# Two-layer recurrent and attention block: four pieces of work moved between VectorE, ScalarE and GpSimd in the second layer's projections

**Profile.** One profiled execution on the slowest core, in us unless ns is written; L12 is line 12 of the kernel. 1 busy time (PEld: TensorE's weight loads), 2 busy tenths in 40 slices (PEclk: granted clock), 3 DMA queues, 4 the chain that ended last, 5 costly groups with the idle time before them and its releaser, 6 DMA issues. The chain is left out here.

```text
span 2175.0 us, 54357 instructions
## 1 busy us (share of the span) xinstructions
PE 1996.0 (92%) x23334; PEld 1020.2 (47%) x23334; DVE 1712.5 (79%) x2284; ACT 1579.7 (73%) x1833; POOL 639.4 (29%) x399
## 2 busy tenths in 40 slices
PE   5999999999996888887789999999999999999987
PEld 2655655655654445544534333344343333444335
DVE  6867667667646999999768888888888888888877
ACT  5545545545545555555489999999999999999972
POOL 1644544544645667667400000000000000000008
PEclk9999999999998898999889999999999999999999
DMA  3000100100112355555632222222222222221229
GB/s 101 20 20 20 40 20 20 39 21 20 53 36 92 87 166 164 141 169 148 171 93 61 66 70 67 72 68 72 59 66 67 68 69 62 58 56 42 70 81 316
DMA packets 134959, 170.24 MB, mean 78 GB/s; under 512 B 14528, under 2 KB 106432, under 8 KB 134464
## 3 DMA queue, kind: packets, MB, share of 16 engines
q1 hardware_dynamic: 132688, 164.53, 26.2%
q10 hardware_dynamic: 2032, 2.24, 0.3%
HBM read 91.21 MB, written 75.50 MB: 77 GB/s over the span
## 5 line engine op out<-in xcount | busy, mean ns | idle before, releaser
L1658 ACT ACTIVATE c_probs<-c_ps_b 128x1536 f32<-128x1536 f32 x544 | 858.2, 1578 | 0.0
L1770 PE MATMUL c_ps_o<-c_probs,c_v 128*32 128x256 f32 (+3 forms) x6656 | 582.7, 453 | 3.9 <-DVE c_probs L1690 0.8
L1690 DVE TENSOR_SCALAR c_probs<-c_probs 128x2048 f32<-128x2048 f32 (+2 forms) x415 | 434.0, 1056 | 70.7 <-ACT c_probs L1658 68.7
L1750 PE MATMUL c_ps_a<-c_qk 24*128 24x256 f16 (+2 forms) x2688 | 445.1, 292 | 28.3 <-ACT c_probs L1657 16.1
L1750 PE MATMUL c_ps_b<-c_qk 24*128 24x256 f16 (+2 forms) x8064 | 453.9, 294 | 0.0
L1657 ACT ACTIVATE c_probs<-c_ps_a 128x512 f32<-128x512 f32 x544 | 390.0, 717 | 4.4 <-PE c_ps_b L1750 2.8
L1750 PEld LDWEIGHTS c_ps_a<-c_qk 24*128 24x128 f16 x2688 | 206.3, 92 | 376.5 <-ACT c_probs L1658 180.8
L1917 POOL TENSOR_TENSOR d_prod<-d_prod,d_x 128x1024 f32<-128x1024 f32 x8 | 26.2, 3289 | 1026.0 <-DVE d_prod L1905 1026.0
L1770 PEld LDWEIGHTS c_ps_o<-c_probs,c_v 128*32 128x32 f32 x6656 | 161.8, 108 | 246.2 <-issue 127.3
L258 POOL TENSOR_TENSOR a_hidh<-a_hid,a_hidh 128x512 f16<-128x512 f32 x128 | 170.1, 1347 | 233.7 <-ACT a_hidh L356 229.8
L1750 PEld LDWEIGHTS c_ps_b<-c_qk 24*128 24x128 f16 x8064 | 212.5, 93 | 0.5 <-issue 0.2
(11 more groups left out here) (245 smaller groups left out, 2941.5 us busy)
## 6 DMA issues: line engine op xcount, KB each, us to landing
c_qk<-qk_d SPq DMA_DIRECT2D x256, 96.0 KB
v_d<-b_val SPq DMA_DIRECT2D x16, 1024.0 KB
c_v<-v_d SPq DMA_DIRECT2D x64, 256.0 KB
rows<-in_x SPq DMA_DIRECT2D x16, 512.0 KB, 4.8
x_d<-rows_out SPq DMA_DIRECT2D x16, 512.0 KB, 3.2
rows<-x_d SPq DMA_DIRECT2D x16, 512.0 KB, 5.0
qk_d<-b_qc SPq DMA_DIRECT2D x64, 128.0 KB
qk_d<-b_kc SPq DMA_DIRECT2D x64, 128.0 KB
```

The source lines that it names most:

```text
L1658: nc.scalar.activation(probs[:, t % NPROB, PARTS[1]], ps_b[:, t % 2], ACT.Exp, scale=unscale).then_inc(exp_b_done, 1)
L1690: nc.vector.tensor_scalar(tile, tile, P_MAX, P_MIN, ALU.min, ALU.max).then_inc(clip_done, 1)
L1750: mm = nc.tensor.matmul(into, k[rows, hk, kt * P:(kt + 1) * P], tokens[rows, hq], start=(i == 0), stop=(i == len(TERMS) - 1), tile_positio ...
L1770: mm = nc.tensor.matmul(ps_o[j * VW:(j + 1) * VW, column:column + w], v[:, kt, j * VW:(j + 1) * VW], probs[:, step % NPROB, j, at:at + w], ...
```

**Old kernel.**

- median of three runs: 2174.83 us (2173.04 to 2175.99)
- profiled execution: 2176.74 us, span 2175.0 us
- TensorE busy, whole span: 1996.0 us (92%), mean granted clock 0.972
- VectorE / ScalarE / GpSimd busy, whole span: 1712.5 / 1579.7 / 639.4 us
- from 850 to 900 us, inside this stage: TensorE 42.33, VectorE 45.89, ScalarE 26.38, GpSimd 34.07 us busy of 50; granted clock 0.90

**Task.**

```python
xn = _layernorm(x, axis=-1)                 # (x - m) / sqrt(v + eps)
# attention operands
c_q = xn @ W_DQ;  Qc = c_q @ W_UQ;  Qr = rope(c_q @ W_QR)     # rope: x*cos + swapped x*sin
c_kv = xn @ W_DKV; Kc = c_kv @ W_UK; Kr = rope(xn @ W_KR); V = c_kv @ W_UV
# feed-forward branch; x_prev is xn one token earlier, zero at the start of a sequence
xr = mu_r * xn + (1.0 - mu_r) * x_prev
xk = mu_k * xn + (1.0 - mu_k) * x_prev
g = silu(sigmoid(xr @ W_r.T) * (square(relu(xk @ W_k.T)) @ W_v.T))
```

**Modification.** GpSimd adds q's rotary parts (VectorE did). ScalarE normalises, as x · rstd + shift with shift = -mean · rstd, which GpSimd works out in two more small operations (VectorE did, with subtract and multiply). The token mix becomes now · mu + prev · (1 - mu): ScalarE writes prev · (1 - mu) from PSUM, shifted by one token, one operation for each of two mixes and two channel halves, and VectorE adds the other term straight from PSUM. The float32 copy of the normalised input (ScalarE) and the difference (GpSimd) are no longer made. The input's low half is made by VectorE from PSUM (GpSimd did, from the copy). TensorE's product with W_KR moves behind the product with W_k, since it overwrites the PSUM tile that the mix now reads.

```diff
                 def rstd_of(n):
                     pool.wait_ge(mv_done, TPC * n + TPC)
+                    pool.wait_ge(xhat_done, TPC * n)
                     nc.gpsimd.tensor_tensor(var_eps[:], mv[:, :, 1], eps[:], ALU.add).then_inc(rstd_done, 1)
-                    pool.wait_ge(rstd_done, 2 * n + 1)
+                    nc.gpsimd.tensor_tensor(shift[:], zeros[:], mv[:, :, 0], ALU.subtract).then_inc(rstd_done, 1)
+                    pool.wait_ge(rstd_done, 4 * n + 2)
                     nc.gpsimd.tensor_tensor(rstd[:], var_eps[:], half[:], ALU.pow).then_inc(rstd_done, 1)
-                def diff_of(n, c, first=False):
...
-                    nc.gpsimd.tensor_tensor(diff[:], xn[:, c % 2, :, 1:CH + 1], xn[:, c % 2, :, 0:CH],
-                                            ALU.subtract).then_inc(diff_done, 1)
-                def xn_low_of(n, c):
-                    pool.wait_ge(xn_high, n + 1)
-                    nc.gpsimd.tensor_tensor(xn_half[:, 1], xn[:, c % 2, :, 1:CH + 1], xn_half[:, 0], ALU.subtract).then_inc(xn_low, 1)
+                    pool.wait_ge(rstd_done, 4 * n + 3)
+                    nc.gpsimd.tensor_tensor(shift[:], shift[:], rstd[:], ALU.mult).then_inc(rstd_done, 1)
...
@@ GpSimd, in each chunk
-                    if left >= 1:
-                        diff_of(n + 1, c + 1)
-                        xn_low_of(n + 1, c + 1)
+                    pool.wait_ge(qr_parts, 2 * n + 2)
+                    nc.gpsimd.tensor_tensor(q_cos[:], q_cos[:], q_sin[:], ALU.add).then_inc(qr_sum, 1)
...
@@ ScalarE
+                def normalise(n, c, first=False):
+                    act.wait_ge(rstd_done, 4 * n + 4)
+                    if not first:
+                        act.wait_ge(xt_done, n)
+                    for j in range(TPC):
+                        nc.scalar.activation(xhat[:, j, :], x[:, c % XS, j, :], ACT.Identity, bias=shift[:, j:j + 1],
+                                             scale=rstd[:, j:j + 1]).then_inc(xhat_done, 1)
                 def xn_of(n, c):
...
-                    nc.scalar.activation(xn[:, s, :, 0:1], before, ACT.Copy).then_inc(xn_done, 1)
-                    nc.scalar.activation(xn[:, s, :, 1:CH + 1], ps_t[:], ACT.Copy, scale=x_scale).then_inc(xn_done, 1)
                     nc.scalar.activation(xn_half[:, 0], ps_t[:], ACT.Copy, scale=x_scale).then_inc(xn_high, 1)
+                    act.wait_ge(mix_done, 2 * KT * n)
+                    nc.scalar.activation(edge[:, :, 0:1], before, ACT.Copy).then_inc(prev_done, 1)
...
+                    for i in (1, 0):
+                        for k in range(KT):
+                            nc.scalar.activation(prev[:, i, k, 1:CH + 1], ps_t[:, k, :], ACT.Copy,
+                                                 scale=mix_prev[:, i, k:k + 1]).then_inc(prev_done, 1)
...
@@ ScalarE, in each chunk: after mixed_high(n + 1) and latents_high(n + 1)
+                    if left >= 2:
+                        normalise(n + 2, c + 2)
...
@@ VectorE
-                def normalise(n, c, first=False):
...
-                        nc.vector.tensor_scalar(xhat[:, j, :], x[:, c % XS, j, :], mv[:, j, 0:1], rstd[:, j:j + 1],
-                                                ALU.subtract, ALU.mult).then_inc(xhat_done, 1)
+                def xn_low_of(n):
+                    dve.wait_ge(xn_high, n + 1)
+                    nc.vector.scalar_tensor_tensor(xn_half[:, 1], ps_t[:], scale[:, X:X + 1], xn_half[:, 0],
+                                                   ALU.mult, ALU.subtract).then_inc(xn_low, 1)
...
                 def mix(n, c, between=None, first=False):
-                    dve.wait_ge(diff_done, n + 1)
...
-                            nc.vector.scalar_tensor_tensor(t[:, k, :], diff[:, k, :], mixes[:, i, k:k + 1],
-                                                           xn[:, c % 2, k, 0:CH], ALU.mult, ALU.add).then_inc(mix_done, 1)
+                            dve.wait_ge(prev_done, PREVS * n + 1 + (KT + k + 1 if i == 0 else k + 1))
+                            nc.vector.scalar_tensor_tensor(t[:, k, :], ps_t[:, k, :], mix_now[:, i, k:k + 1],
+                                                           prev[:, i, k, 0:CH], ALU.mult, ALU.add).then_inc(mix_done, 1)
...
@@ VectorE, in each chunk
-                    dve.wait_ge(qr_parts, 3 * n + 2)
-                    nc.vector.tensor_tensor(q_cos[:], q_cos[:], q_sin[:], ALU.add).then_inc(qr_parts, 1)
...
                     if left >= 1:
-                        mix(n + 1, c + 1, aggregate if left >= 2 else None)
+                        xn_low_of(n + 1)
+                        mix(n + 1, c + 1, (lambda: aggregate(n + 2)) if left >= 2 else None)
                         xk_low_of(n + 1)
-                    if left >= 2:
-                        normalise(n + 2, c + 2)
...
@@ TensorE
-                    channels(ps_t[0:VW + D_R, 0, :], w_kr, xn_half, slice(None)).then_inc(kr_mm, 1)
                     pe.wait_ge(sig_done, n + 1)
                     pe.wait_ge(xk_low, n + 1)
                     pe.wait_ge(w_low, len(parts))
                     for m in range(KT):
                         mm = channels(ps_b[:, m, :], w_k, xk_half, slice(m * P, (m + 1) * P))
                     mm.then_inc(k_mm, 1)
+                    channels(ps_t[0:VW + D_R, 0, :], w_kr, xn_half, slice(None)).then_inc(kr_mm, 1)
```

More of the change, by code:

```diff
@@ L897, in layer1_projections @@
         half = sb("b_half", [P, TPC])
-        zero_col = sb("b_zero", [P, KT, 1])
+        zero_col = sb("b_zero", [P, 2 * KT, 1])
         stats = sb("b_stats", [P, TPC, 6])
@@ L902, in layer1_projections @@
         rstd = sb("b_rstd", [P, TPC])
+        shift = sb("b_shift", [P, TPC])
+        zeros = sb("b_zeros", [P, TPC])
         xhat = sb("b_xhat", [P, TPC, DIM])
-        xn = sb("b_xn", [P, 2, KT, CH + 1])
+        prev = sb("b_prev", [P, 2, KT, CH + 1])
+        PREVS = 2 * KT + 1
+        mix_now = sb("b_mix_now", [P, 2, KT])
+        mix_prev = sb("b_mix_prev", [P, 2, KT])
         xn_half = sb("b_xnh", [P, 2, KT, CH], F16)
-        diff = sb("b_diff", [P, KT, CH])
         x_r, x_k = (sb(f"b_x{n}", [P, KT, CH]) for n in "rk")
@@ L944, in layer1_projections @@
         xt_done = sem("b_xt_done")
-        xn_done = sem("b_xn_done")
+        prev_done = sem("b_prev_done")
         xn_high = sem("b_xn_high")
         xn_low = sem("b_xn_low")
-        diff_done = sem("b_diff_done")
         mix_done = sem("b_mix_done")
@@ L975, in layer1_projections @@
         qr_parts = sem("b_qr_parts")
+        qr_sum = sem("b_qr_sum")
         qr_high = sem("b_qr_high")
@@ L996, in layer1_projections @@
                   (raw_uk, WUK, flat(x_k)[:, 0:DIM]), (raw_uv, WUV, flat(x_k)[:, DIM:2 * DIM]),
-                  (raw_kr, WKR, x_r[:, :, 0:VW + D_R]), (mixes[:], X, diff[:, :, 0:KT]))
+                  (raw_kr, WKR, x_r[:, :, 0:VW + D_R]), (mixes[:], X, x_r[:, :, P:P + KT]))
         act_normed = ((raw_q, WQ, x_k[:, KT - 1, 0:QW]), (raw_r, WR, sig_r[:, 0:KT]), (raw_k, WK, sig_r[:, KT:2 * KT]), (raw_o, WO, relu[:, 0].rearrange("p (k n) -> p k n", k=KT)))
@@ L1079, in _ @@
                 pool.memset(eps[:], LN_EPS).then_inc(consts_set, 1)
-                pool.wait_ge(consts_set, 4)
+                pool.memset(zeros[:], 0.0).then_inc(consts_set, 1)
+                pool.wait_ge(consts_set, 5)
                 def rstd_of(n):
                     pool.wait_ge(mv_done, TPC * n + TPC)
+                    pool.wait_ge(xhat_done, TPC * n)
                     nc.gpsimd.tensor_tensor(var_eps[:], mv[:, :, 1], eps[:], ALU.add).then_inc(rstd_done, 1)
-                    pool.wait_ge(rstd_done, 2 * n + 1)
+                    nc.gpsimd.tensor_tensor(shift[:], zeros[:], mv[:, :, 0], ALU.subtract).then_inc(rstd_done, 1)
+                    pool.wait_ge(rstd_done, 4 * n + 2)
                     nc.gpsimd.tensor_tensor(rstd[:], var_eps[:], half[:], ALU.pow).then_inc(rstd_done, 1)
-                def diff_of(n, c, first=False):
-                    pool.wait_ge(xn_done, 2 * n + 2)
-                    if not first:
-                        pool.wait_ge(mix_done, 2 * KT * n)
-                    nc.gpsimd.tensor_tensor(diff[:], xn[:, c % 2, :, 1:CH + 1], xn[:, c % 2, :, 0:CH],
-                                            ALU.subtract).then_inc(diff_done, 1)
-                def xn_low_of(n, c):
-                    pool.wait_ge(xn_high, n + 1)
-                    nc.gpsimd.tensor_tensor(xn_half[:, 1], xn[:, c % 2, :, 1:CH + 1], xn_half[:, 0], ALU.subtract).then_inc(xn_low, 1)
+                    pool.wait_ge(rstd_done, 4 * n + 3)
+                    nc.gpsimd.tensor_tensor(shift[:], shift[:], rstd[:], ALU.mult).then_inc(rstd_done, 1)
                 def xr_low_of(n):
@@ L1105, in _ @@
                 pool.memset(val[:], 0.0).then_inc(consts_set, 1)
-                pool.wait_ge(consts_set, 5)
+                pool.wait_ge(consts_set, 6)
                 for s in range(2):
```

(55 more changed lines are left out.)

**Outcome.** Change in run time: -1.6%.

The changed kernel takes 2139.27 us (2137.13 to 2140.74) against 2174.76 us: a ratio of 0.9837, 95% interval 0.982 to 0.9854, or 35.5 us less. Its profiled span is 2137.2 us, against 2175.0 us.

A forecast was written before the change was run, and what follows sets the result against it. TensorE was taken as nearly full and held up by VectorE. About 2.0 us a chunk (1.6 and 0.4), 30 us over fifteen steady chunks, less 3 us in the first: 2175 - 30 + 3 = 2148 us, range 2132 to 2165.

The forecast's parts named there:

- the wait before the W_v product shrinks by the distance between VectorE's sum and ScalarE's later copy of k: Each chunk, before W_v: copy of k, behind four mix operations, ends near 868.0; k's low half starts 1.6 us earlier.
- the sum held VectorE for 4.2 us, and moving it frees that time: q's rotary sum on VectorE, 865.41 to 869.6: holds VectorE 4.21 us, delaying k's low half; the change takes it away.
- the term for the normalisation: TensorE's 0.9 us wait a chunk before the q products, behind VectorE's normalisation, mostly goes: another 0.4 us or so.
- the first chunk loses 3 us: First chunk: some 3 us lost, as normalisation waits for the scales and the input's low half for the weights'.
- the clock: TensorE: a higher granted clock, as it idles less, could add to the gain; no size given.
- The feared way to a slower kernel: ScalarE: eight new operations at 1.0 us each delay copies of k and q some 3 us; about 2190 us; slower: 0.07.

**Why the direction held, and which term was mis-sized.**

The forecast was 2148 us, 27 us faster; measured were 2139.27 us, 35.5 us faster, inside the range of 2132 to 2165 us. That the two lie this close is in part luck: the steady chunks gave back 45.8 us where 30 were forecast, and 6.3 us that the forecast had put at nothing were lost at the end of the stage.

**The main cause.** Before, the chunk of 23.53 us was set by a loop through VectorE and GpSimd, and two places of that loop are the gain: q's rotary sum on VectorE, which lasted 4.54 us on average because it was held until GpSimd had finished its run on SBUF, and VectorE's four normalising operations, 3.2 us with 0.9 us of waiting ahead. Both had to go for the whole gain. With the sum's wait removed alone (one operand left in PSUM, no work moved) the kernel took 2157.41 us; with the normalisation alone on ScalarE, 2178.66 us, no better than the 2175.08 us measured beside it (one of its ten executions, at a higher clock, took 2157.4 us); with both, and the old mix, 2128.67 us. With only one of them gone TensorE still waited in every chunk, about 3.0 us where the sum's wait was gone and 3.7 us where the normalisation was, and its work behind that wait ran in part at the 1.2 GHz level (granted clock down to 0.50) on the path that then set the chunk.

**Right: the wait before the W_v product shrinks by the distance between VectorE's sum and ScalarE's later copy of k.** Said were 1.6 us a chunk, with ScalarE's four mix operations as the new limit. Measured: the wait fell by 2.0 us, from 3.54 to 1.54, and k's low half now waits 2.59 us for ScalarE. By the chunk it was worth less than said: with the normalisation put back on VectorE this wait stayed at 1.54 us, and the chunk was 22.22 us, 1.31 less than before.

**Right in effect, wrong in its reason: the sum held VectorE for 4.2 us, and moving it frees that time.** The prediction took it for work of VectorE. It was a wait: with the very same instruction put back on VectorE in the changed kernel, it took 0.87 us and the kernel 2138.81 us. What freed VectorE was that GpSimd lost the difference and the input's low half at that place. With the sum alone moved to GpSimd, and those two left there, the kernel gained 2 us (2172.42 us). The same holds for a part of the normalisation, which the prediction took for 3.4 us of work: the first of the four operations took 2.22 us beside GpSimd's low half of the mixed input, the others 0.40 us each.

**Mis-sized: the term for the normalisation.** Its removal was put at 0.4 us a chunk. With the normalisation back on VectorE the changed kernel took 2160.44 us, and the chunk 22.22 us instead of 20.47: the term was 1.75 us. The prediction had set it by the wait that could be seen before the change, 0.9 us, but that wait was small only because another, the sum's, came in the same chunk: with the sum's wait gone alone, it was 3 us. The chunk as a whole fell by 3.06 us and not by 2.0 us.

**Right in its reason, by an offset in its size: the first chunk loses 3 us.** Measured were 2.9 us, from 35.58 to 38.52 us up to the first W_v product. The two delays that were named, ScalarE's normalisation behind the scales (5.25 us of waiting) and the input's low half behind the weights' (10.17 us of waiting on TensorE), put the layer's first product 6.8 us later; the rest of that chunk gave 3.9 us back, mostly by shorter waits before the q products (1.86 us less) and before the W_v product (1.6 us less).

**Open in the prediction, now answered: the clock.** It rose from 0.92 to 1.00 in the stage, but before the change the slow stretch cost nothing by itself: a W_v product of 3.72 us and one of 6.72 us left the chunk at 23.5 us alike. TensorE, which the prediction took for nearly full, had 3 us to spare there. The clock does count where only one of the two is gone: with the normalisation alone moved, the next W_v product began 21.71 us behind one of 3.72 us, and 23.88 us behind one of 6.57 us. This is read from the traces and from the one fast execution; no run set the clock alone.

**Not foreseen: 6.3 us are given back at the end of the stage.** From the last W_v product to the attention's first matmul it took 15.12 us before and takes 21.46 us after. The sync engine's last store is issued at 1051.89 us, 15.9 us after the last W_v product, against 9.7 us before; the last four stores of q take 5.84 us to issue, against 2.47 us. That the chunks come faster than their stores drain is a reading of the traces, and no run tested it. In other kernels the same stretch took 18.61 us at chunks of 22.22 us (normalisation put back) and 23.60 us at 19.80 us (the fastest), which fits; but 20.03 us at 23.36 us (the sum alone on GpSimd), so the pace of the chunks is not all of it.

The feared way to a slower kernel, eight new ScalarE operations at 1.0 us each, did not come about: by busy time they took 0.5 to 0.6 us each.

The parts of the change that move the token mix to PSUM and the input's low half to VectorE are not needed for the gain; the kernel without them was 10.6 us faster. What they do in the changed kernel is to shorten GpSimd's run beside the sum, which one operand from PSUM does for less.

**What to carry to other kernels.**

When an elementwise operation on VectorE lasts several times as long as others of its shape, look at what GpSimd does until it ends: it may be a wait, and for an operation with two operands in SBUF, one of them left in PSUM can remove it without moving any work. Where a loop runs through two waits on the same engine, removing one alone moves the wait to the next place, so size each by the loop that remains and not by the wait that the profile shows now. And check what stands behind a moved wait: a stretch of TensorE at half the clock that was hidden in one place can be the critical path in the other.

**What the runs showed of the hardware.**

- A sum of 128x512 float32 on VectorE with both operands in SBUF took 4.54 us on average beside a run of GpSimd operations on SBUF, 0.87 us beside the end of one, and 0.69 us with one operand in PSUM. In one chunk of the kernel before it began while one GpSimd operation ran (865.17 to 867.05 us) and was not let in before the next one (867.02 to 869.07), but ended 0.55 us after that one; in the kernel with 0.87 us it ended 0.56 us after GpSimd. When the sum no longer waits, the next such operation does: q's low half rose from 0.67 us to 1.46 us on average with the sum on GpSimd, and to 3.42 us in the fastest kernel.
- Four normalising operations on VectorE, with one tensor operand, in SBUF, took 3.19 us: the first 2.22 us, from 854.28 to 856.50 us, 0.15 us past the end of GpSimd's low half of the mixed input, and the others 0.40 us each. On ScalarE four take 2.07 us with GpSimd busy beside them, and 2.07 us in the first chunk, where GpSimd ran nothing.
- After TensorE had stood for 3.65 us, the granted clock was 0.50 in the 3.1 us that followed, and the W_v product took 6.57 us instead of 3.72 us; after waits of 1.54 us in the changed kernel, and of 1.77 us with the normalisation put back, it was 1.00 throughout. The Trainium skill describes, in "TensorE: Matmul & The Clock Gate", section "HAM oscillation — how this bites in real kernels", a loop in which each burst of matmuls starts cold behind a wait; the traces agree where this was read, with 0.50 behind that wait of 3.65 us and behind one of 2.95 us before the q products, with the sum's wait alone removed. The rows also show behind 3.54 us a product of 3.72 us, at full clock, in three chunks of the kernel before, so the length of the wait alone does not tell it.
